# One gate-times-up product for both feed-forwards' tokens in a pipelined feed-forward, recurrence, feed-forward kernel

### Which function is being tuned?

```python
x = x + 0.5 * ffn(layernorm(x))
x = x + attn(layernorm(x))          # two recurrent layers, each with its own residual
x = x + 0.5 * ffn(layernorm(x))

def _ffn(x, gw, uw, dw):            # one expert
    return silu(x @ gw.T) * (x @ uw.T) @ dw.T

def step(h, uv_t):                  # one step of one recurrent layer, 1,024 in a row
    u_t, v_t = uv_t
    gate = sigmoid(u_t)
    cand = tanh(v_t + h @ W_h.T + b_h)
    h_new = gate * cand + (1.0 - gate) * h
    return (h_new, h_new @ W_out.T + b_out)
```

### What does the change do?

Before, a job whose tokens belong to both feed-forwards has two multiplies of 128 columns, "a" five and "b" six halves after its start, each counted by a semaphore of its own. After, it has one multiply over the columns of both, five halves after the start, counted by one semaphore, and the gate products and the down products on TensorE wait for that count. A job with tokens of one feed-forward only (the first four windows and the last four) has one multiply of 128 columns as before, for "b" one half earlier.

```diff
--- before.py
+++ after.py
@@ -40,7 +40,7 @@
 JOB0 = -15
 
 GATE_UP = ((0, 0, (0, 1)), (1, 0, (2,)), (1, 1, (0,)), (2, 1, (1, 2)))
-SILU, MULTIPLY, DOWN = 4, dict(a=5, b=6), dict(a=8, b=9)
+SILU, MULTIPLY, DOWN = 4, 5, dict(a=8, b=9)
 WEIGH, ACCUMULATE = dict(a=11, b=16), dict(a=12, b=17)
 BASE_P0, BASE_P1, BASE_P2, BASE_FB, BASE_FA = 0, 2 * START, 2 * START + 32, 2 * START + 37, 84
 EPS = 1e-5
@@ -229,7 +229,7 @@
         fed = sem("fed")
         gu_ready = sem("gu_ready")
         silu_ready = sem("silu_ready")
-        hid_ready = {h: sem(f"hid_ready_{h}") for h in "ab"}
+        hid_ready = sem("hid_ready")
         dn_ready = sem("dn_ready")
         weighted_ready = {h: sem(f"weighted_ready_{h}") for h in "ab"}
         acc_done = {h: sem(f"acc_done_{h}") for h in "ab"}
@@ -742,14 +742,13 @@
                                              scalar=W_SCALE, in1=w_hi[g][:, part], op0=ALU.mult,
                                              op1=ALU.subtract).then_inc(lo_made, 1)
 
-            def multiply(win, h, w, j):
-
-                n, c = CH[j % CHUNKS], cols[h]
-                if h == halves(win, w)[0][0]:
-                    dve.wait_ge(silu_ready, win.count(JOBS, w + 1, j + 1))
+            def multiply(win, on, w, j):
+
+                n, c = CH[j % CHUNKS], span(on)
+                dve.wait_ge(silu_ready, win.count(JOBS, w + 1, j + 1))
                 dve.scalar_tensor_tensor(out=hidden[win.parity(w + j)][0:n, c], in0=gu[win.parity(w + j)][0:n, 1, c],
                                          scalar=UNSCALE, in1=silu[win.parity(w + j)][0:n, c], op0=ALU.mult,
-                                         op1=ALU.mult).then_inc(hid_ready[h], 1)
+                                         op1=ALU.mult).then_inc(hid_ready, 1)
 
             def window(win):
                 for k in range(HALVES):
@@ -775,11 +774,8 @@
                                 data0=at_step(coef[l][d % 2], t),
                                 data1=feed[g % 2][:, l].rearrange("p s c -> p (s c)")[:, 0:STATE - 1],
                                 initial=0.0, op0=ALU.mult, op1=ALU.add).then_inc(h_ready[l], 1)
-                    for h in "ab":
-                        for j, w, on in jobs_at(win, k, MULTIPLY[h]):
-                            for hh, d in on:
-                                if hh == h:
-                                    multiply(win, h, w, j)
+                    for j, w, on in jobs_at(win, k, MULTIPLY):
+                        multiply(win, on, w, j)
                     if win.active(0, TILES):
                         in_1(win, k, 0)
                     if win.active(-1, TILES):
@@ -868,8 +864,8 @@
                 src = xs[win.parity(w)]
                 if g == 0 and 0 in passes:
 
-                    for h, d in last_of(win, w, j < 2):
-                        pe.wait_ge(hid_ready[h], win.count(JOBS, d, j - 1))
+                    if win.count(JOBS, w + 1, j - 1):
+                        pe.wait_ge(hid_ready, win.count(JOBS, w + 1, j - 1))
                     if j == 0:
                         for h, d in on:
                             pe.wait_ge(ffn_in[h].sem["dve"], ffn_in[h].past(win, "dve", "low", d))
@@ -901,9 +897,7 @@
 
                     for hh, d in last_of(win, w, e < 2):
                         pe.wait_ge(weighted_ready[hh], win.count(FFNS, d, e - 1))
-                for hh, d in on:
-                    if hh == h:
-                        pe.wait_ge(hid_ready[h], win.count(JOBS, d, j + 1))
+                pe.wait_ge(hid_ready, win.count(JOBS, w + 1, j + 1))
                 mm = pe.matmul(dn[win.parity(w + e)][:, cols[h]], hidden[win.parity(w + j)][0:n, cols[h]],
                                wd[0:n, j, :], start=(ch == 0 and h == first),
                                stop=(ch == CHUNKS - 1), skip_group_check=True)
```

### What does the profiler show before the change?

One profiled execution on the slowest core, in us unless ns is written; L12 is line 12 of the kernel. 1 busy time (PEld: TensorE's weight loads), 2 busy tenths in 40 slices (PEclk: granted clock), 3 DMA queues, 4 the chain that ended last, 5 costly groups with the idle time before them and its releaser, 6 DMA issues.

```text
span 1021.7 us, 36074 instructions
## 1 busy us (share of the span) xinstructions
PE 946.5 (93%) x11828; PEld 761.6 (75%) x11828; DVE 793.2 (78%) x4906; ACT 535.9 (52%) x3058; POOL 385.6 (38%) x899
## 2 busy tenths in 40 slices
PE   1799999999999999999999999999999999999988
PEld 1676778777777777777778777777777777777666
DVE  3656677888888888888888888888888888776653
ACT  2633444555555555555555555555555555444343
POOL 7323232535353443435352535343343423221222
PEclk9999999999999999999999999999999999999999
DMA  7000000000000000000000000000000000000000
GB/s 222 4 2 4 2 5 3 5 3 3 7 3 7 3 7 3 7 3 8 3 7 2 6 4 2 7 3 7 3 8 3 4 3 5 2 5 2 4 2 6
DMA packets 11726, 9.93 MB, mean 10 GB/s; under 512 B 1970, under 2 KB 10516, under 8 KB 11540
## 3 DMA queue, kind: packets, MB, share of 16 engines
q1 hardware_dynamic: 11540, 7.63, 2.6%
HBM read 6.58 MB, written 1.05 MB: 7 GB/s over the span
## 4 chain that ended last, share of the span: by engine, by line
PE 68%; DVE 17%; issue 5%; POOL 5%; ACT 4%; POOLq 0%; DVEq 0%
PE gu L885 23%; PE dn L907 21%; PE zb L931 19%; DVE hist L773 8%; ACT feed L578 4%; DVE feed L797 3%; POOL rt_exps_a L429 2%; DVE hidden L750 2%; DVE w_lo L741 1%; PE zb L814 1%; DVE coef L640 1%; PE zb L823 1%; PE zb L820 1%; PE zb L844 1%; PE zb L817 1%
## 5 line engine op out<-in xcount | busy, mean ns | idle before, releaser
L578 ACT ACTIVATE feed<-zb 128x4 f32<-128x4 f32 x2048 | 288.8, 179 | 429.9 <-PE zb L931 425.3
L773 DVE TENSOR_TENSOR_SCAN hist<-coef,feed 128x23 f16<-128x23 f32 x2048 | 338.5, 203 | 134.5 <-ACT feed L578 103.8
L885 PE MATMUL gu<-xs,w_hi 128*128 128x256 f16 (+3 forms) x2160 | 425.8, 267 | 5.3 <-DVE w_lo L741 4.0
L907 PE MATMUL dn<-wd,hidden 128*128 128x128 f32 (+1 forms) x2028 | 419.6, 295 | 7.6 <-DVE hidden L750 4.8
L931 PEld LDWEIGHTS zb<-hist,wh_hi 128*128 128x128 f16 x4096 | 263.7, 96 | 185.8 <-DVE hist L773 156.4
L931 PE MATMUL zb<-hist,wh_hi 128*128 128x2 f16 x4096 | 342.9, 169 | 35.8 <-DVE hist L773 27.3
L907 PEld LDWEIGHTS dn<-wd,hidden 128*128 128x128 f32 (+1 forms) x2028 | 299.3, 190 | 18.9 <-DVE hidden L750 6.3
L885 PE MATMUL gu<-xs,w_lo 128*128 128x256 f16 (+3 forms) x1080 | 285.2, 267 | 0.0
L931 PE MATMUL zb<-hist,wh_lo 128*128 128x2 f16 x2048 | 272.2, 164 | 0.0
L750 DVE SCALAR_TENSOR_TENSOR hidden<-gu,silu 128x128 f32<-128x128 f32 (+1 forms) x864 | 235.9, 274 | 27.3 <-ACT silu L589 26.6
L797 DVE TENSOR_TENSOR feed<-hist 128x16 f32<-128x16 f16 x1104 | 212.0, 192 | 40.5 <-DVE hist L773 1.6
(11 more groups left out here) (125 smaller groups left out, 587.9 us busy)
## 6 DMA issues: line engine op xcount, KB each, us to landing
w<-expert_gate SPq DMA_DIRECT2D x4, 352.0 KB, 6.1
w<-expert_up SPq DMA_DIRECT2D x4, 352.0 KB, 6.5
x<-x SPq DMA_DIRECT2D x32, 32.0 KB, 2.1
wd<-expert_down SPq DMA_DIRECT2D x4, 256.0 KB, 6.3
out<-acc_b SPq DMA_DIRECT2D x32, 32.0 KB, 1.8
wd<-expert_down SPq DMA_DIRECT2D x2, 192.0 KB, 7.3
wi<-w_in SPq DMA_DIRECT2D x1, 256.0 KB
w<-shared_gate SPq DMA_DIRECT2D x1, 176.0 KB, 2.4
```

What stands on the lines that cost most here:

```text
L578: act.activation(c_slots, z.unsqueeze(2).to_broadcast([P, SEQS, 2]), ACT.Tanh, scale=1.0 / Z_SCALE).then_inc(c_ready[l], 1)
L773: dve.tensor_tensor_scan(out=hist[:, place(g, l):place(g, l) + STATE - 1], data0=at_step(coef[l][d % 2], t), data1=feed[g % 2][:, l].rearr ...
L885: mm = pe.matmul(dst, part[g][:, r], src[:, low, c], start=(g == 0 and p == 0), stop=(p == last), skip_group_check=True)
L907: mm = pe.matmul(dn[win.parity(w + e)][:, cols[h]], hidden[win.parity(w + j)][0:n, cols[h]], wd[0:n, j, :], start=(ch == 0 and h == first) ...
```

### How long did it take before?

| | |
|---|---|
| time, median of 3 (lowest to highest) | 1023.96 us (1023.78 to 1025.24) |
| the profiled execution: own time, span | 1023.82 us, 1021.7 us |
| busy: TensorE matmul, VectorE, ScalarE, GpSimd | 946.5, 793.2, 535.9, 385.6 us |
| busy from 320 to 800 us (480 us) | TensorE 456.8, VectorE 408.3, ScalarE 275.1 us |
| granted TensorE clock | 0.999 of full |
| multiplies on VectorE (L750) | 864, 235.9 us |
| silu on ScalarE (L589) | 540, 181.4 us |

### What was predicted before the run?

TensorE was taken to bound the kernel mostly (busy 946.5 of 1021.7 us), the recurrence's loop the rest. 13 us gained in even-half jobs against 9 us lost in odd-half ones, about 4 us gained, gave 1020 us, range 1010 to 1031.

### What happened to the run time?

Change in run time: +1.6%.

The changed kernel takes 1040.76 us (median of 4; 1039.84 to 1042.63) against 1024.6 us for the kernel before (median of 4; 1023.78 to 1025.6): ratio 1.016, 95% interval 1.0141 to 1.0178. It is slower by 16 to 17 us, above the predicted range.

A forecast was written before the change was run, and what follows sets the result against it.

The forecast's parts named there:

- The work taken off VectorE: Silu multiplies on VectorE: 324 pairs fall from 548 to about 412 ns each, 44 us less work, little on the path.
- the 412 estimated: Price in ns of a 256-column multiply on VectorE, from 274 at 128 columns and 1.08 ns a column.
- Even-half jobs: 14 of 27 jobs: second multiply ahead of the next scan goes, first grows 138 ns; 80 ns gained each, 13 us.
- Odd-half jobs: 13 of 27 jobs: wide multiply just ahead of a scan holds it 0.1 us; 60 ns lost each, 9 us.
- The second multiply behind the scan: In odd-half jobs on VectorE: the multiply that goes away was said to have cost nothing.
- The way to the other side: Even-half gain hidden under ScalarE's wait or TensorE's queue, odd-half 0.1 us exposed in two pairs of three: about 1033 us.
- the first gain: The gain forecast for jobs starting in the first half of a step: 80 ns each, 13 us.

### Why was the prediction wrong?

The main cause: the wide multiply holds VectorE longer than the gaps of the recurrence's loop last. In 14 of 27 jobs it stands in an even half, between a scan and the feed addition that needs it; in 13 in an odd half, between the feed addition and the next scan. The b multiply that it replaces had stood in another gap and cost less than the overrun does. The kernel went from 1024.6 to 1040.8 us. Cutting the wide multiply back to 128 columns, in the same place and with the same semaphore (the product for the tokens of b is left out), brought it to 1013.1 us; two separate 128-column multiplies in the one place made it 1053.6 us.

- **The work taken off VectorE (324 pairs, 136 ns each, 44 us).** As a sum of lengths this came true: the multiplies' busy time fell from 235.9 to 191.3 us, the wide one took 407 ns against the 412 estimated. As time of the engine it did not: neighbours overlap. Behind a 128-column multiply the next operation started 0.19 us after the multiply did, behind the wide one 0.31 us or a little more, so a pair of 0.38 us became 0.31 to 0.335. VectorE's busy time was 793.2 us before and 795.1 after. The Trainium skill, "Perfetto Trace Analysis", section "Optimizing Scalar/DVE Operations", says that a profiled latency is about twice the engine's own fixed cost, since the wait for the write's acknowledgement overlaps the next instruction; this trace agrees in kind, 0.27 us of length and 0.19 to the next start.

- **Even-half jobs (a gain of 80 ns each was forecast).** This is the step that failed. The forecast set the 274 ns of the second multiply, which goes away ahead of the next scan, against 138 ns by which the first grows, and gave that growth no price of its own where it stands. With the wide multiply in even halves only, the kernel took 11.1 us more than before, 66 ns lost for each of 168 jobs. Both sides of it can be read. With the second multiply left out altogether and the first at 128 columns, a step of this kind fell from 0.936 to 0.880 us: the removal gives 56 ns. The growth of the first one from 128 to 256 columns took the step from 0.880 to 0.986: it costs 106 ns. The gap between scan and feed addition is free for one 128-column multiply and no more: where nothing else stood in it, the addition started 0.104 us after the scan's end with no multiply (median), 0.104 with one, and 0.231 with the wide one. And the addition feeds the next scan, which waited another 0.13 us after it with nothing between the two: a latency that the second multiply used to fill. In 139 of the 168 steps that scan started more than 0.06 us after the tanh it needs, against 98 before.

- **Odd-half jobs (a loss of 60 ns each was forecast).** Right in kind and near in size: with the wide multiply in odd halves only, the kernel lost 6.7 us, 43 ns for each of 156 jobs. The next scan started more than 0.06 us after its tanh in 94 of 156 such steps, before in 14, and the mean time from the feed addition's end to it grew from 0.240 to 0.295 us. That the size was near is in part luck. The forecast let the multiply hold the scan for its whole recorded length, 0.41 us, which made the scan 0.1 us late, and then took a part off for TensorE. The engine lets the scan start 0.33 us after the wide multiply does, and from the start of the addition to the scan the median grew by 0.03 us only, from 0.39 to 0.43. The second multiply behind the scan, priced at nothing, was not quite free: with it left out and nothing wide, the step behind took 0.782 us instead of 0.816. In the changed kernel that step took 0.806 us, with 28 feed additions of over 0.3 us in such steps against 12 before.

- **The way to the other side (the first gain hidden, two in three of the odd losses exposed, 1033 us).** It did not go far enough, since it too took the even half to be at worst free.

- **The down product's wait.** The forecast had no term for it. In even halves it is real: of TensorE's idle time ahead of the down products 8.1 us are put down to the multiply in the changed kernel and 4.8 before, over the whole run, and their mean length is 300 ns instead of 295. It is not the main cause. The kernel with two multiplies back to back had no such waits from 320 to 800 us and lost more, 85 ns in each even-half step, and the one with the wide multiply in odd halves only had none there either and lost 6.7 us. Nor can it lengthen the step of its own job: the down product comes three halves after the multiply, behind TensorE's products for the next scan, and so can only hold later steps. With the wide multiply in even halves only, the job's own step grew by 47 ns and the two behind it by 19 ns together, which times 168 is 8 and 3 us of the 11. By this reading the wait is worth 3 us at most there, an estimate. TensorE's own idle time leaves more room: in that kernel its wait for scans from 320 to 800 us did not grow (15.8 us before, 14.1 there, against 28.7 with two multiplies back to back), and what its matmuls idled more was ahead of the down products (0.6 us before, 4.2 there). That fits an engine which, once stopped there, finds the late scan ready; but no run takes the wait out alone, and its share in the even half stays open to that extent. Issuing the down product later took the waits away and made TensorE's order worse by more (1062.7 us).

- **The shared semaphore.** It costs nothing: with one semaphore and no wide multiply the kernel took 1023.59 us, ratio 0.9994 (0.9985 to 1.0004).

One contribution was read from the traces and not isolated. Some feed additions take over 0.3 us instead of 0.18, 75 of 1,104 before and 112 after, held under a GpSimd operation (the section on the hardware shows one). Among the even-half steps whose addition was short the mean still grew, from 0.878 to 0.945 us, so the overrun doesn't need them. The 36 more in the middle windows are worth about 6 to 9 of the 16 us, an estimate: in even-half steps 16 more, and a step with a long addition takes 0.13 us more than one with a short in the changed kernel and 0.27 in the one before; behind odd-half steps 16 more at 0.19 and 0.24 us; elsewhere 4 more at 0.15 and 0.12 us.

### What carries over to other kernels?

Where an in-order engine serves a latency-bound loop and fills its gaps with other work, compare the piece of filler with the gap, not the engine's busy share: two pieces that fit one gap each can cost less than one merged piece that saves instructions, as here 1024.6 against 1040.8 us. Read what an operation costs from start to next start, not from its recorded length, for the lengths of neighbours overlap. And when one part of a change is tried alone, compare the stretches that it should leave untouched before the totals are believed.

### What did the runs show of the hardware?

A feed addition that starts while GpSimd accumulates a feed-forward's output (line 463) can be held until that ends. Kernel after:

```profile
505.96 0.45 POOL L463 TENSOR_TENSOR acc_b<-weighted_b,acc_b 128x128 f32<-128x128 f32 x1 [1.35 <-ACT weighted_b L560]
...
505.99 0.46 DVE L793 TENSOR_TENSOR feed<-hist 128x16 f32<-128x16 f16 x1
...
506.56 0.21 DVE L772 TENSOR_TENSOR_SCAN hist<-coef,feed 128x23 f16<-128x23 f32 x1
```

The accumulation ends at 506.41. The feed addition started 0.03 us behind it and took 0.46 us instead of 0.18, until 506.45; the next scan started at 506.56. All 112 long additions started under an accumulation, and nine in ten end 0.037 to 0.042 us after it; in the kernel before it is the same for 75. Not every overlap does this. Of the feed additions that started at least 0.16 us before the end of a GpSimd addition of two tensors (lines 463, 472, 485 and 448) 95 of 99 before and 143 of 145 after ended 0.03 to 0.05 us behind it. Under GpSimd's power operations (lines 413 and 429) and its operations with one tensor input (lines 419, 440 and 445) none did, of 121 before and 105 after.

The Trainium skill, "SBUF — State Buffer", section "Who interferes with whom", says that a VectorE instruction with two SBUF inputs contends with a GpSimd instruction that reads SBUF, and that issue order decides who blocks. The traces agree for GpSimd's additions, where the held one had started second. They differ for the power operations and those with one input, which read SBUF as well and held nothing. No multiply, which has one input in PSUM, was lengthened so: the longest took 0.293 us before and 0.424 after.

Where multiplies added two to the semaphore instead of one, each of them showed an extra semaphore instruction on VectorE, 384 in the kernel with the wide multiply in even halves only. With these gone that kernel took 1040.0 instead of 1042.4 us.
